# Cross attention with shared keys and values: keys kept in fp32, high parts cast by GpSimd, values turned from the kept keys

## What was changed

ScalarE copies each chunk of keys once, whole, in fp32, into one of two buffers (`kept`). GpSimd casts the two halves from there into `stacks`, with a drain ahead and behind; VectorE subtracts as before. The values are fp32 turns of the kept chunk by the identity matrix in place of the matmuls by `halves`. GpSimd's casts of the next batch's context and its query blocks are spread over the units, for both cross attentions. The probabilities and their turns lie at other places in the same memory, to make room for `kept`.

```diff
-                self.p = [w1[i].rearrange(flat)[:, 0:KEYS] for i in range(2)]
-                self.pT = [w2[i].rearrange(flat)[:, 0:KT * P].rearrange("p (t r) -> p t r", t=KT) for i in range(2)]
+                turned = 2 * KEYS
+                kept = turned + 2 * KT * P
+                self.p = [w_all[:, i * KEYS:(i + 1) * KEYS] for i in range(2)]
+                self.pT = [w_all[:, turned + i * KT * P:turned + (i + 1) * KT * P]
+                           .rearrange("p (t r) -> p t r", t=KT) for i in range(2)]
+                self.kept = [w_all[:, kept + i * CHUNK:kept + (i + 1) * CHUNK] for i in range(2)]
@@ pe_v
-                    m, c = i // 4, i % 4
-                    pe.wait_ge(self.k_lo, 8 * self.U(b) + i + 1)
-                    pe.wait_ge(self.halves_ready, 1)
-                    for a, kt in enumerate(self.TURNS[c]):
+                    pe.wait_ge(self.k_kept, 8 * self.U(b) + i + 1)
+                    for a, kt in enumerate(self.TURNS[i % 4]):
                         n = self.TILES[kt]
-                        for quad in range(2):
-                            ins = pe.matmul(ps[0:n, into, a * P + quad * 64:a * P + quad * 64 + 64],
-                                            self.stacks[:, 2 * m + quad, kt * P:kt * P + n], self.halves,
-                                            start=True, stop=True)
+                        ins = pe.transpose(ps[0:n, into, a * P:(a + 1) * P], self.kept[i % 2][:, a * P:a * P + n], ident)
@@ pool
+            def pool_k(self, pool, b, m, c):
+
+                if not self.shared:
+                    return
+                a, w = self.span(c, "k")
+                n = 8 * self.U(b) + 4 * m + c
+                pool.wait_ge(self.k_kept, n + 1)
+                pool.drain()
+                for half in range(2):
+                    rows_ = slice(64 * half, 64 * half + 64)
+                    pool.tensor_copy(self.stacks[rows_, 2 * m + half, a:a + w], self.kept[n % 2][rows_, 0:w])
+                pool.drain().then_inc(self.k_hi, 1)
...
                 for b in range(B):
-                    if b:
-                        self.pool_x(pool, b)
-                    for m in range(K2):
-                        self.pool_q(pool, b, m)
+                    for j in range(self.nj):
+                        k = self.slots(b, j)[0]
+                        if k[0] < B:
+                            self.pool_k(pool, *k)
+                        if b + 1 < B and j < 4:
+                            self.pool_x(pool, b + 1, j)
+                        if b + 1 < B and j in (4, 7):
+                            self.pool_q(pool, b + 1, j // 5)
@@ act_k
-                act.wait_ge(self.k_psum, 8 * self.U(b) + 4 * m + c + 1)
+                n = 8 * self.U(b) + 4 * m + c
+                act.wait_ge(self.k_psum, n + 1)
+                if self.shared:
+                    if n >= 2:
+                        act.wait_ge(self.v_psum, n - 1)
+                        act.wait_ge(self.k_hi, n - 1)
+                    act.activation(self.kept[n % 2][:, 0:w], bank(at, w), ACT.Copy).then_inc(self.k_kept, 1)
+                    return
```

More of the change, by code:

```diff
@@ L50 @@
 CONSTS = dict(ident=P, causal=S, head_scale=2, model_scale=2, diff=P, first_of=E, spectrum=2 * S, basis=2 * D,
-              split9=E + 1, rest9=1, fold=S, negative=P, head_of4=4,
+              split9=E + 1, rest9=1, negative=P, head_of4=4,
               head_of4_top=4, head_of4_end=4, sel_rows=32, sel_sums=32,
@@ L756, in __init__ @@
                          "k_high", "k_low", "v_psum", "v_kept", "pv_psum", "pv_copied", "rows_psum", "rows_taken", "oT_final",
-                         "y_psum", "v_ones", "halves_ready")
+                         "y_psum", "v_ones", "k_kept")
                 if not XSEM:
@@ L761, in __init__ @@
                  self.k_psum, self.k_hi, self.k_lo, self.v_psum, self.v_kept, self.pv_psum, self.pv_copied,
-                 self.rows_psum, self.rows_taken, self.oT_final, self.y_ps, self.v_ones, self.halves_ready) = (XSEM[n] for n in names)
+                 self.rows_psum, self.rows_taken, self.oT_final, self.y_ps, self.v_ones, self.k_kept) = (XSEM[n] for n in names)
                 self.s_psum, self.max_ready, self.exp_done, self.pT_psum, self.pT_act, self.pT_dve = UNIT
@@ L772, in __init__ @@
                 ends = []
[L773 to L776, removed]
+                xlo, xhi, self.stacks, self.q_low, qhi, qlo, whi, wlo = carve(
+                    (K2, W), (K2, W), (4, W), (4, 4 * S), (4, N), (4, N), (nw, D), (nw, D), memory=rounded, ends=ends)
                 self.q_all = hT_rounded[:, :].rearrange("p (a n) -> p a n", a=4)
@@ L786, in __init__ @@
                                        for g in range(K2)])
-                flat = "p a b -> p (a b)"
-                self.p = [w1[i].rearrange(flat)[:, 0:KEYS] for i in range(2)]
-                self.pT = [w2[i].rearrange(flat)[:, 0:KT * P].rearrange("p (t r) -> p t r", t=KT) for i in range(2)]
+                turned = 2 * KEYS
[4 more added lines that the diff above has]
+                self.kept = [w_all[:, kept + i * CHUNK:kept + (i + 1) * CHUNK] for i in range(2)]
                 self.oT = hn[:, :, :].rearrange("p t d -> p (t d)").rearrange("p (k n) -> p k n", k=K2)
@@ L986, in sp, with pool_x @@
                         sp.dma_start(self.ctx[:, k, :], ctxT[b, k * P:(k + 1) * P, :]).then_inc(self.loaded, 16)
-            def pool_x(self, pool, b):
+            def pool_x(self, pool, b, c):
                 pool.wait_ge(self.loaded, 32 * self.U(b) + 32)
-                for c in range(4):
-                    if b:
-                        pool.wait_ge(self.k_psum, 8 * self.U(b - 1) + 4 + c + 1)
-                    a, w = self.span(c, "k")
-                    pool.tensor_copy(self.xT["hi"][:, :, a:a + w], self.ctx[:, :, a:a + w]).then_inc(self.x_hi, 1)
+                if b:
+                    pool.wait_ge(self.k_psum, 8 * self.U(b - 1) + 4 + c + 1)
+                a, w = self.span(c, "k")
+                pool.tensor_copy(self.xT["hi"][:, :, a:a + w], self.ctx[:, :, a:a + w]).then_inc(self.x_hi, 1)
+            def pool_k(self, pool, b, m, c):
+                if not self.shared:
+                    return
+                a, w = self.span(c, "k")
+                n = 8 * self.U(b) + 4 * m + c
[5 more added lines that the diff above has]
+                pool.drain().then_inc(self.k_hi, 1)
             def pool_q(self, pool, b, m):
@@ L1021, in pool @@
                 pool.drain().then_inc(self.v_ones, 1)
-                if self.shared:
-                    pool.tensor_copy(self.halves, const("fold")).then_inc(self.halves_ready, 1)
                 pool.wait_ge(wp_loaded[self.slot], 64 * self.loads)
@@ L1028, in pool @@
                 pool.tensor_tensor(self.w["lo"], kv, own(self.w["hi"]), ALU.subtract).then_inc(self.w_ready, 1)
-                self.pool_x(pool, 0)
+                for c in range(4):
+                    self.pool_x(pool, 0, c)
+                for c in range(4):
+                    self.pool_k(pool, 0, 0, c)
                 pool.wait_ge(self.q_ready, 4 * self.order + 4)
+                for m in range(K2):
+                    self.pool_q(pool, 0, m)
                 for b in range(B):
-                    if b:
-                        self.pool_x(pool, b)
-                    for m in range(K2):
-                        self.pool_q(pool, b, m)
+                    for j in range(self.nj):
[6 more added lines that the diff above has]
+                            self.pool_q(pool, b + 1, j // 5)
             def act_k(self, act, b, m, c, at):
                 a, w = self.span(c, "k")
-                act.wait_ge(self.k_psum, 8 * self.U(b) + 4 * m + c + 1)
+                n = 8 * self.U(b) + 4 * m + c
[6 more added lines that the diff above has]
+                    return
                 for half in range(2):
                     rows_ = slice(64 * half, 64 * half + 64)
[L1044 to L1048, removed]
+                    ins = act.activation(self.stacks[rows_, 2 * m + half, a:a + w], ps[rows_, at, 0:w], ACT.Identity,
+                                         bias=cols[rows_, self.bk(m)])
                 ins.then_inc(self.k_hi, 1)
@@ L2656, in shape_constants @@
     c["sel_sums"] = owner & (p[:, None] % 32 == HD)
-    c["fold"] = (p[:, None] % S == np.arange(S)[None, :])
     c["slots"] = np.tile(np.arange(1, CAP + 1), (P, 1))
```

## The computation

```python
x = x + _L2_xattn_ref(_layernorm(x, axis=-1), ctx_1024, ctx_1024, L2_xattn_Wq, L2_xattn_Wo)
# ctx_1024: (8, 1601, 256), x: (8, 64, 256)
# per head: softmax(q k^T * 16 ** -0.5) v, with q = x Wq^T, k = v = ctx Wq^T, then Wo^T
```

## Where the time went without the edit

| | |
|---|---|
| time, median of 3 (lowest to highest) | 2784.82 us (2783.99 to 2789.31) |
| the profiled execution: own time, span | 2784.89 us, 2783.1 us |
| busy over the span: TensorE, VectorE, ScalarE, GpSimd | 90%, 58%, 42%, 11% |
| the stage of the change | from about 1378 to 1830 us |
| busy in the 100 us from 1500 to 1600: TensorE, VectorE, ScalarE, GpSimd | 98.18, 73.37, 68.10, 19.40 us |
| granted clock of TensorE there, as a share of full | 1.00 |

### Its profile

How to read it: one execution, slowest core, us unless ns; L and a number is a source line. 1 busy time by engine, 2 the same in 40 slices (tenths; PEclk the granted TensorE clock), 3 DMA queues, 4 the chain that set the end, 5 groups by cost and what they waited for, 6 DMA issues and landing times.

```text
span 2783.1 us, 47631 instructions
## 1 busy us (share of the span) xinstructions
PE 2503.1 (90%) x19582; PEld 1897.5 (68%) x19582; DVE 1615.2 (58%) x3283; ACT 1172.8 (42%) x1943; POOL 297.0 (11%) x265
## 2 busy tenths in 40 slices
PE   6999999889888887879899999979997999999678
PEld 3788888545445476568678888757995777777435
DVE  5665564263463556467667777656655666666342
ACT  3333333123232322332256666634333666666421
POOL 1221111000000000110221111010003111111000
PEclk9999999989999889889999999988998999999779
DMA  3000000111001021032100100011211110000232
GB/s 123 24 25 25 25 25 31 50 34 51 22 30 53 0 68 43 16 106 91 48 25 25 49 25 25 2 62 61 92 46 48 36 38 25 25 25 2 72 118 99
DMA packets 74637, 124.74 MB, mean 45 GB/s; under 512 B 5652, under 2 KB 56118, under 8 KB 74423
## 3 DMA queue, kind: packets, MB, share of 16 engines
q1 hardware_dynamic: 74424, 121.69, 12.8%
HBM read 121.16 MB, written 0.52 MB: 44 GB/s over the span
## 4 chain that ended last, share of the span: by engine, by line
PE 61%; issue 17%; DVE 14%; ACT 4%; DVEq 3%; POOL 1%; DMA 1%; POOLq 0%; SPq 0%; ACTq 0%
PE ps L1377 7%; PE ps L878 7%; PE ps L1354 5%; PE ps L896 5%; PE ps L863 4%; PE ps L821 4%; PE ps L864 3%; PE ps L243 2%; PE ps L847 2%; PE ps L251 2%; PE ps L1748 2%; PE ps L365 2%; PE ps L838 1%; PE ps L1365 1%; DVE w L1153 1%
## 5 line engine op out<-in xcount | busy, mean ns | idle before, releaser
L878 PE MATMUL ps<-consts,w 128*128 128x128 f32 (+1 forms) x1664 | 279.3, 281 | 29.9 <-ACT w L1082 14.9
L1145 DVE TENSOR_REDUCE scratch<-ps 128x1 f32<-128x512 f32 (+1 forms) x512 | 262.1, 568 | 44.4 <-PE ps L864 41.6
L1082 ACT ACTIVATE w<-ps 128x512 f32<-128x512 f32 x256 | 153.2, 598 | 273.6 <-PE ps L878 273.6
L1087 ACT ACTIVATE w<-ps,scratch 128x512 f32<-128x512 f32 (+1 forms) x384 | 256.5, 704 | 25.0 <-DVE scratch L1147 18.5
L1153 DVE COPY w<-ps 128x512 f32<-128x512 f32 (+1 forms) x256 | 125.0, 488 | 229.7 <-PE ps L878 229.0
L878 PEld LDWEIGHTS ps<-consts,w 128*128 128x128 f32 (+1 forms) x1664 | 195.3, 140 | 78.3 <-issue 36.6
L365 PE MATMUL ps<-rounded 128*128 128x512 f32 x984 | 239.5, 402 | 8.6 <-issue 5.9
L365 PEld LDWEIGHTS ps<-rounded 128*128 128x128 f32 x984 | 188.6, 195 | 51.6 <-issue 6.3
L1377 PE MATMUL ps<-scratch 128*128 128x256 f32 (+2 forms) x896 | 205.4, 383 | 0.0
L863 PE MATMUL ps<-rounded,hT_rounded 128*128 128x512 f32 (+1 forms) x512 | 201.9, 394 | 2.9 <-POOL rounded L1009 2.4
L821 PE MATMUL ps<-rounded 128*128 128x512 f32 (+1 forms) x768 | 189.9, 386 | 9.2 <-DVE rounded L1124 9.2
(11 more groups left out here) (365 smaller groups left out, 4220.6 us busy)
## 6 DMA issues: line engine op xcount, KB each, us to landing
scratch<-in_ctxT SPq DMA_DIRECT2D x32, 801.0 KB, 5.6
w<-in_w_l SPq DMA_DIRECT2D x16, 1024.0 KB, 7.6
scratch<-in_ctx SPq DMA_DIRECT2D x24, 512.0 KB, 5.5
w<-in_w_l SPq DMA_DIRECT2D x16, 512.0 KB, 4.4
w<-in_w_l SPq DMA_DIRECT2D x27, 256.0 KB, 3.0
scratch<-in_w_l SPq DMA_DIRECT2D x6, 1024.0 KB, 13.1
w<-in_fc_w SPq DMA_DIRECT2D x8, 512.0 KB, 4.5
w<-in_mproj_w SPq DMA_DIRECT2D x4, 1024.0 KB, 8.0
```

The source lines that it names most:

```text
L878: ins = pe.transpose(ps[0:n, 4, i * P:(i + 1) * P], self.p[J % 2][:, kt * P:kt * P + n], ident)
L1082: act.activation(o, i, ACT.Copy).then_inc(self.pT_act, 1)
L1087: act.activation(self.p[J % 2][:, a:z], ps[:, 0:4, :].rearrange("p a b -> p (a b)")[:, a:z], ACT.Exp, bias=self.st[:, J % 2:J % 2 + 1]).th ...
L1145: dve.tensor_reduce(part[:, c:c + 1], bank(c, self.WIDTHS[c]), AX.X, ALU.max)
```

## Expected

TensorE, busy 98 of each 100 us, was taken to bound the second cross attention. At most 19 us saved, about half back as waits, left 9 to 10 us of gain: 2775 us predicted, range 2763 to 2790.

## Timing with the edit

The edit hardly moved the run time (-0.15%).

The changed kernel takes 2782.44 us (median of 20 runs, 2780.84 to 2787.21); the kernel before took 2787.09 us in the 20 runs beside them. The ratio is 0.9985, with a 95% interval of 0.9978 to 0.9992: 4.65 us less, between 2.2 and 6.1. That is faster, by a little less than half of the 9.8 us that were forecast.

What follows compares the result with a forecast made beforehand.

Steps and rivals of the forecast that it cites:

- the 9.8 us that were forecast: Whole kernel: 9 to 10 us of gain remain after about half of at most 19 us returns as waits.
- TensorE's work: Second cross attention: a group of values falls from 0.81 to 0.44 us, 19 us less at most over the stage.
- The ring in a full unit: Second cross attention: closed chain through ScalarE, GpSimd and VectorE to the next maximum, 7.0 us against 6.7 before.
- What comes back: Second cross attention: about half of the 19 us saved on TensorE returns as waits, leaving 9 to 10 us.
- about half of the 19 us back as waits: TensorE runs only a few tenths ahead before a turn waits for VectorE's copy, so about half the saving returns.
- 52.4 us for eight units after and 53.5 before: Eight units: the ring gives 52.4 us after; TensorE alone would need 51 and takes 53.5 before the change.
- The start of the stage at no cost: Start of the second cross attention: costs nothing, as VectorE is busy with queries while GpSimd casts.
- The way to the other side: GpSimd's part takes 2.3 us instead of 1.4; a 7.9 us ring sets full units, about 2800 us; slower 0.16.

## Looking back

### Why the prediction was right in its mechanism and wrong in its size

The time lies within the forecast range of 2763 to 2790 us. A change of 0.15% is in the class "within 0.2%", though, which was given a chance of 0.20, against 0.64 for faster by over 0.2%.

The stage works through 64 units of two heads each, eight to a batch. In the fourth and the eighth unit of a batch the chunk of keys is the short one of 65; the other six are called full here.

**The main cause.** The change took about 2.4 us per batch from TensorE, the busiest engine (six full groups of values at 0.37 us and, as an estimate, two short ones at 0.1), and put GpSimd's casts between ScalarE and VectorE. That closed a chain that no engine can overlap, the ring: VectorE's maxima, ScalarE's exponentials and its kept copy, GpSimd's two casts, VectorE's two subtractions, and the next unit's maxima. One turn of it takes 6.96 us, more than five of the six full units took before (6.44 to 6.86 us), so 2.05 of the 2.4 us came back as waits, and a batch went from 53.71 to 53.36 us. Experiments that changed the ring alone moved the full units and the time with it (below).

**TensorE's work: right.** The forecast was that a group of values, 0.81 us of the chain of waits as eight matmuls, becomes 0.44 us as four fp32 turns, 19 us less in the stage at most. TensorE's busy time over the whole kernel fell by 17.1 us (2503.1 and 2486.0 us), and the chain of the changed kernel has the new group at just what was forecast:

```profile
1526.53 0.44 PE ps L836 x4
```

When VectorE was let start its first subtraction after the first cast, which shortens the ring, eight units took 51.9 us against 53.7 before: 1.8 of the 2.4 us came through.

**The ring in a full unit: right.** The forecast was a closed chain of 7.0 us. It measured 6.96 us in the changed kernel, and a cast of 64x512 took 0.63 us where half the partitions were taken to cost what a cast of 128x512 did (0.616). A third cast lengthened full units by 0.76 us and the kernel to 2821.28 us. With the first subtraction let go after the first cast, full units were 6.48 us, and the kernel took 2774.03 us, 13 us below the kernel before on that chip, where the change as made gained 4.65. With the ring but the old matmuls for the values the kernel took 2791.08 us, 3.7 us more than before.

**What comes back: wrong.** The step that failed is "about half of the 19 us back as waits", and under it the terms of 52.4 us for eight units after and 53.5 before, 1.1 us of gain a batch. They measured 53.36 and 53.71: 0.35 us of gain. Three terms were mis-sized.

The first is the unit in which VectorE also forms the quotient of the batch before. It was taken as any full unit of 7.0 us; it takes 7.44, and VectorE waits for only 0.48 us of it, so it is VectorE's own work that sets it. The second is the two short units, put at 5.2 us each by the length of the ring. One takes 5.00, but the other 6.12, since there TensorE's late scores, not the ring, set the pace: VectorE waits 0.56 and 0.22 us for them, as it did in that unit before the change (0.56 and 0.21).

```profile
1535.88 0.69 DVE L1164 TENSOR_REDUCE scratch<-ps 128x1 f32<-128x512 f32 x1 [0.56 <-PE ps L860]
1536.79 1.42 DVE L1164 TENSOR_REDUCE scratch<-ps 128x1 f32<-128x512 f32 x3 [0.22 <-PE ps L860]
```

The third is the unit of before, which was put into the sum by its mean, 6.6 or 6.7 us, read off two places of TensorE's chain four units and 26.5 us apart. Eight units take 53.71 us, so the other four take 27.2. Unit by unit it was 6.44 in two of the six full ones, 6.85 in three and 7.62 in the one with the quotient: the ring of 6.96 lay above the first five, and they lost 0.1 to 0.5 us each, while the sixth won 0.2. The six full units together lost 1.2 us a batch, and the two short ones won 1.5.

**The start of the stage at no cost: a small miss.** The first score came 0.3 us later after GpSimd's start in the stage than before (31.7 against 31.4 us). Then VectorE waited 3.7 us for GpSimd's casts ahead of its first subtractions in the loop, where it had waited 2.8 us for ScalarE before, and the first unit took 7.34 us against 6.51. Together that is about 1 us, of which the ring of 6.96 us explains half.

**The way to the other side: it didn't happen, but its mechanism is real.** Had GpSimd taken 2.3 us instead of 1.4, the forecast was about 2800 us with a ring of 7.9. With one cast more the ring was 7.7 us and the kernel took 2821.28 us. By the forecast's own terms, six units of 7.9 and two of 5.2 against 53.7 a batch, the price of that way would have been 33 us and the time 2818; it was put too low.

**What isn't settled.** The measured gain is 4.65 us, and its interval begins at 2.2. In the pair of profiled executions the stage of the change is only 0.5 us shorter, from one layer norm to the next (477.8 and 477.2 us). From the first to the last final maximum it is 2.3 us shorter (419.6 and 417.3 us), 0.2 us go at the start, and behind the last unit it is 1.5 us longer (17.6 and 19.1 us), where the engines do the same work. There the granted clock of TensorE fell earlier: the last 52 products of the stage took 0.98 us before, with a granted clock of 0.93 in the 1.4 us around them, and 1.71 us after, with 0.50 in the 2.4 us around them, the lower of its two levels (1.2 and 2.4 GHz).

```profile
1829.87 0.98 PE L896 MATMUL ps<-w,scratch 128*32 128x64 f32 x52
```

```profile
1829.00 1.71 PE L892 MATMUL ps<-w_all,scratch 128*32 128x64 f32 x52
```

In the 7.1 us ahead of them TensorE was busy for 4.0 us in both. The four kernels of the experiments took 18.7 to 19.2 us for this part, so it may belong to the change; one profile of the kernel before can't tell.

The later cross attention, whose engines do the same work in both, is 4.0 us shorter (536.6 and 532.6 us). Most of that goes with the granted clock of TensorE as this stage begins, a mix of its two levels while the engine is idle for a third of the time: 0.77 of full before and 0.84 after, with about the same number of matmuls in 45 and in 42 us.

```profile
2089.00:2134.00 45.00, 31.02 (x138) 22.77 (x139) 24.22 (x45) 10.19 (x19) 19.83 (x18) 0.77 0.19 73
```

```profile
2090.00:2132.00 42.00, 28.05 (x136) 19.89 (x137) 23.85 (x43) 10.17 (x18) 19.81 (x18) 0.84 0.21 79
```

Of the four experiments, which have the changed kernel's work in that attention, three show 0.77 there, with 535.7 to 536.8 us for the stage, and one 0.84, with 531.9 us. So the same work there does not fix the clock. Whether it goes with the execution or with how a kernel arrives at this stage, and whether the change moves it often enough to matter in the median, wasn't tried; part of the 4.65 us may be this and not the turns.

### What to carry to other kernels

When an engine with much idle time is put between two others, look for the closed chain it joins and add up one turn of it, unit by unit, not on the mean: here GpSimd, idle for two thirds of the stage, lengthened each full unit by 0.76 us for one more cast of 0.62 and its drain. Let the next engine start after each part of a handed-on block, not after the whole: a drain and a signal after each of GpSimd's two casts took another 8 to 11 us off, twice what the change itself brought. And a saving on the busiest engine is worth only what its nearest rival ring leaves free, here 0.35 us of 2.4 per batch of eight units.

### What the hardware showed besides

GpSimd's cast of 128x1024 took 1.04 us alone and up to 2.09 us where VectorE's subtraction with both inputs in SBUF ran beside it. The kernel before, in the timeline of VectorE alone and then of GpSimd alone:

```profile
1516.82 1.22 DVE L1124 TENSOR_TENSOR rounded<-scratch,rounded 128x1024 fp32r<-128x1024 f32 x1
```

```profile
1517.18 1.76 POOL L996 CAST rounded<-scratch 128x1024 fp32r<-128x1024 f32 x1 [6.02 <-PE ps L821]
```

After the change, the casts of the context fall beside VectorE's subtractions from PSUM, which have one input in SBUF, and all 21 of this size from 1390 to 1860 us take their 1.04 us (mean of 1359 ns before, 1041 after). VectorE's instructions kept their durations in both (1.22 us for the subtraction from SBUF, 0.69 for that from PSUM). The Trainium skill, on the page "SBUF — State Buffer" under "Who interferes with whom", says that a VectorE instruction with two SBUF inputs contends with a GpSimd instruction that reads SBUF, and one with at most one SBUF input outside the two-port modes does not. This case's trace agrees with both, 1.76 against 1.04 us. It hardly bore on the result: GpSimd's casts of the keys took 1.26 us for two in full units, and 1.55 only in the unit with the quotient, where VectorE's own work ended after them.
